# Local attention stacks: another order of calls on four engines, two one-column activations, and projection weights in six transfers

**Profile.** How to read it: one execution, slowest core, us unless ns; L and a number is a source line. 1 busy time by engine, 2 the same in 40 slices (tenths; PEclk the granted TensorE clock), 3 DMA queues, 4 the chain that set the end, 5 groups by cost and what they waited for, 6 DMA issues and landing times. The chain is left out here.

```text
span 1003.1 us, 24822 instructions; the slowest of 8 cores (993.2 to 1003.1 us)
## 1 busy us (share of the span) xinstructions
PE 855.3 (85%) x7416; PEld 597.5 (60%) x7471; DVE 653.0 (65%) x1606; ACT 530.4 (53%) x1041; POOL 503.4 (50%) x499
## 2 busy tenths in 40 slices
PE   4997669989899899998999986787778889878898
PEld 3775445666656666566566665456555656657566
DVE  4876567877888777887788873573556665633433
ACT  0343456876768768677686772342225556533221
POOL 6000488786787877878778780203035644500000
PEclk9999799999999999999999999998868878777899
DMA  8100032145225425215412130530502210200000
GB/s 261 53 10 9 11 73 44 39 95 132 44 44 146 81 44 144 48 39 120 111 39 49 40 75 2 148 107 6 182 1 37 38 23 17 38 2 1 1 1 11
DMA packets 139203, 59.30 MB, mean 59 GB/s; under 512 B 122913, under 2 KB 135714, under 8 KB 137922
## 3 DMA queue, kind: packets, MB, share of 16 engines
q1 hardware_dynamic: 139074, 57.71, 24.3%
HBM read 29.90 MB, written 0.52 MB: 30 GB/s over the span
## 5 line engine op out<-in xcount | busy, mean ns | idle before, releaser
L458 POOL TENSOR_TENSOR lo_rn<-lo_ssq,lo_power 128x8 f32<-128x8 f32 x96 | 169.9, 1774 | 16.8 <-DVE lo_ssq L558 16.1
L475 POOL TENSOR_TENSOR lo_t<-lo_qc,lo_table 128x256 f32<-128x256 f32 x192 | 149.0, 802 | 58.3 <-ACT lo_qc L797 49.1
L963 PE MATMUL bank<-lo_wqkv,lo_hT 128*128 128x512 f32 x288 | 143.0, 600 | 6.0 <-ACT lo_sq L805 3.8
L571 DVE TENSOR_TENSOR lo_t<-lo_qc,lo_table 128x512 f32<-128x512 f32 x96 | 74.9, 780 | 10.6 <-ACT lo_qc L797 7.5
L118 POOL MEMSET n_power<- 128x2 f32 x8 | 0.8, 101 | 155.9 <-POOLq L1266 81.4
L980 PE MATMUL bank<-ident_sb,lo_qr 128*128 128x128 f32 x384 | 60.8, 281 | 16.1 <-DVE lo_hu L676 10.9
L592 DVE TENSOR_TENSOR lo_qr<-lo_t,lo_rn 128x512 f32<-128x512 f32 x96 | 65.2, 688 | 13.5 <-POOL lo_t L487 12.2
L980 PEld LDWEIGHTS bank<-ident_sb,lo_qr 128*128 128x128 f32 x384 | 41.9, 142 | 52.7 <-issue 52.7
L487 POOL TENSOR_TENSOR lo_t<-lo_t 128x512 f32<-128x512 f32 x48 | 61.1, 1273 | 17.8 <-DVE lo_t L571 17.7
L549 DVE TENSOR_REDUCE lo_ssq<-lo_sq 128x8 f32<-128x512 f32 x96 | 64.1, 678 | 4.5 <-ACT lo_sq L805 4.5
L963 PEld LDWEIGHTS bank<-lo_wqkv,lo_hT 128*128 128x128 f32 x288 | 46.2, 190 | 30.0 <-issue 28.3
(11 more groups left out here) (345 smaller groups left out, 1940.6 us busy)
## 6 DMA issues: line engine op xcount, KB each, us to landing
lo_vw<-lo_vtok SPq DMA_DIRECT2D x180, 128.0 KB, 3.4
lo_wqkv<-in_lo_Wqkv_dram SPq DMA_DIRECT2D x6, 1536.0 KB, 7.9
rf_W<-in_rf_W_dram SPq DMA_DIRECT2D x2, 2048.0 KB, 10.5
lt_vw<-lt_vtok SPq DMA_DIRECT2D x28, 128.0 KB, 3.0
lo_wo<-in_lo_Wo_dram SPq DMA_DIRECT2D x6, 512.0 KB, 8.9
lo_w<-in_lo_W_dram SPq DMA_DIRECT2D x6, 341.0 KB, 7.1
lt_wqkv<-in_lt_Wqkv_dram SPq DMA_DIRECT2D x2, 768.0 KB, 6.7
lo_w<-in_lo_W_dram SPq DMA_DIRECT2D x6, 192.0 KB, 7.1
```

The lines of the kernel that those rows point to most:

```text
L458: pool.tensor_tensor(out=rn[:, n % 4, :], in0=ssq[:, n % 4, :], in1=power[:], op=ALU.pow)\
L475: last = pool.tensor_tensor(out=dst[:, :, o:o + 32], in0=src[:, :, s:s + 32], in1=table[:, i // SEQ % 2, u // 2, row, o:o + 32].unsqueeze( ...
L571: dve.tensor_tensor(out=fresh(t1[:, n % TB, :], HD), in0=fresh(qc[:, n % 4, :], HD), in1=table[:, i // SEQ % 2, t, row, :].unsqueeze(1).to ...
L963: pe.matmul(psum[bank][:], hT[:, i % 2, t * P:(t + 1) * P], wqkv[:, i // SEQ % 2, col:col + CW], start=True, stop=True).then_inc(qkv_ready ...
```

**Starting point.**

| what | before |
|---|---|
| time, median of three executions | 1007.08 us (1006.39 to 1008.9) |
| the profiled execution | 1004.65 us; span 1003.1 us, slowest of 8 cores (993.2 to 1003.1 us) |
| busy share of the span | PE 85%, PEld 60%, DVE 65%, ACT 53%, POOL 50% |
| 32-window stack, PE busy of 40 us | 36.52 from 340, 36.63 from 380, 36.49 from 420 us; granted clock 1.00 |
| the same stretches, other engines busy | DVE 31.42 to 32.46, ACT 28.77 to 29.01, POOL 31.15 to 31.91 us |
| one projection chunk on PE | two matmul records of 600 ns in the mean, about 1.0 us together |
| one square on ACT (sq); one activation of a single column elsewhere | 605 ns; 204 ns |
| ACT table load | 1283 ns; the first gate call and the next exponentials each have one |
| 64-window stack, one hidden product on PE | from 796.64 us for 3.37 us; the Gelu table load from 797.96 us for 1.28 us |
| transfer of one layer's projection weights | 1536 KB, 7.9 us to landing (median) |

**Reference program.**

```python
x = x + stack(layernorm(x))

def stack(x):
    for i in range(DEPTH):
        x = attn_layer(shift_tokens(x), Wqkv[i], q_scale[i], k_scale[i], Wo[i]) + x
        x = ffn_layer(shift_tokens(x), ln_g[i], ln_b[i], W1[i], b1[i], W2[i], b2[i]) + x
    return x

def attn_layer(x, Wqkv, qs, ksc, Wo):
    q, k, v = jnp.split(x @ Wqkv, 3, -1)
    q, k, v = (sh(q), sh(k), sh(v))          # heads of 64
    q, k = l2norm(q) * qs, l2norm(k) * ksc
    q = q * cos * scale + rotate_half(q) * sin * scale
    k = k * cos * inv + rotate_half(k) * sin * inv
    out = local_attention(q, k, v)           # a window sees itself and the window before it
    return out @ Wo

def ffn_layer(x, g, bln, W1, b1, W2, b2):
    a, gate = jnp.split(layer_norm(x, g, bln) @ W1 + b1, 2, -1)
    return a * jax.nn.gelu(gate, approximate=False) @ W2 + b2
```

**Patch.** The order of the calls in the loops of GpSimd, VectorE, ScalarE and TensorE is another one in both stacks, which share the code; the loops of three engines also begin at another call of the same cycle. ScalarE gets two calls on a single column in each iteration, one with Gelu ahead of `copy_fhT` and one with Exp after `copy_oT(i - 1, 1)`. The projection weights of a layer are loaded in six transfers of 512 columns (of 256 columns in the 64-window stack); inside the loop two of them are issued in the first iteration of the layer before, and four in its second, between the transfers of v.

```diff
--- before.py
+++ after.py
@@ -166,7 +166,7 @@
 
 
 
-    CLEARED, CONSTANTS = 8, 32
+    CLEARED, CONSTANTS, PARTS = 8, 32, 6
 
     def __init__(self, nc, ctx, name, W, H, depth, wts):
         def sb(n, shape, dt=F32):
@@ -197,15 +197,26 @@
         self.sd = sb("sd", [P, 2, 512])
         self.hu = sb("hu", [P, HCH, TOK])
         self.cleared, self.const_ld = sem("cleared"), sem("const_ld")
-        self.attn_w = [Count(sem(f"attn_w{w}"), 16 * 3) for w in range(2)]
+        self.attn_w = [Count(sem(f"attn_w{w}"), 16 * (2 + self.PARTS)) for w in range(2)]
         self.ffn_w = [Count(sem(f"ffn_w{w}"), 16 * 4) for w in range(2)]
 
-    def load_attn(self, sp, l):
+    def load_projection(self, sp, l, part):
+
+        s, n = l % 2, 3 * self.H * HD // self.PARTS
+        cols = slice(part * n, (part + 1) * n)
+        sp.dma_start(self.wqkv[:, s, cols], self.wts["Wqkv"][l][:, cols]).then_inc(self.attn_w[l % 2].sem, 16)
+
+    def load_output(self, sp, l):
 
         s, ld, wts = l % 2, self.attn_w[l % 2].sem, self.wts
-        sp.dma_start(self.wqkv[:, s], wts["Wqkv"][l]).then_inc(ld, 16)
         sp.dma_start(self.wo[:, s], wts["Wo"][l].rearrange("(a k) n -> k a n", k=P)).then_inc(ld, 16)
         sp.dma_start(self.scales[:, s], wts["qks"][l].partition_broadcast(P)).then_inc(ld, 16)
+
+    def load_attn(self, sp, l):
+
+        for part in range(self.PARTS):
+            self.load_projection(sp, l, part)
+        self.load_output(sp, l)
 
     def load_ffn(self, sp, l):
 
@@ -309,6 +320,7 @@
 
         norm = NormStream(nc, ctx, before, x, z, None, ident, psum)
         idle = sb("idle", [P, 1])
+        ready = [sb("ready_gelu", [P, 1]), sb("ready_exp", [P, 1])]
         table = sb("table", [P, 2, NT, 4, HD])
         maskb = sb("maskb", [P, 2, 512], BF16)
 
@@ -431,14 +443,23 @@
 
                 sp.wait_ge(cleared, own.CLEARED)
                 for i in range(N):
+                    l, first = i // SEQ + 1, i % SEQ == 0
+                    ahead = i >= SEQ and l < depth
                     load_vw(i, 0)
+                    if ahead and not first:
+                        own.load_projection(sp, l, 2)
+                        own.load_projection(sp, l, 3)
                     load_tail(i)
+                    if ahead and not first:
+                        own.load_projection(sp, l, 4)
                     load_vw(i, 1)
-                    l = i // SEQ + 1
-                    if i % SEQ == 0 and i and l < depth:
-
+                    if ahead and not first:
+                        own.load_projection(sp, l, 5)
+                    if ahead and first:
                         sp.wait_ge(y_ready.sem, y_ready.done(i - 1, NT - 1))
-                        own.load_attn(sp, l)
+                        own.load_output(sp, l)
+                        own.load_projection(sp, l, 0)
+                        own.load_projection(sp, l, 1)
                         sp.wait_ge(fy_ready.sem, fy_ready.done(i - 1))
                         sp.wait_ge(hu_ready.sem, hu_ready.done(i - 1, HCH - 1))
                         own.load_ffn(sp, l)
@@ -498,27 +519,27 @@
                         .then_inc(frs_ready.sem, 1)
 
                 for i in range(-1, N + 1):
+                    turn_half(i, 0, "q")
+                    turn_half(i, 0, "k")
+                    norms(i, 0, "q")
+                    norms(i, 0, "k")
+                    turn_half(i, 1, "q")
+                    summed_k(i, 0)
+                    norms(i, 1, "q")
+                    turn_half(i, 1, "k")
+                    turn_half(i, 2, "q")
+                    summed_k(i, 1)
+                    deviation(i - 1)
+                    norms(i, 1, "k")
+                    norms(i, 2, "q")
+                    turn_half(i, 2, "k")
+                    norms(i, 2, "k")
+                    summed_k(i, 2)
+                    turn_half(i, 3, "q")
+                    norms(i, 3, "q")
+                    norms(i, 3, "k")
                     turn_half(i, 3, "k")
                     summed_k(i, 3)
-                    turn_half(i + 1, 0, "q")
-                    turn_half(i + 1, 0, "k")
-                    norms(i + 1, 0, "q")
-                    summed_k(i + 1, 0)
-                    norms(i + 1, 0, "k")
-                    norms(i + 1, 1, "q")
-                    turn_half(i + 1, 1, "q")
-                    norms(i + 1, 1, "k")
-                    turn_half(i + 1, 1, "k")
-                    turn_half(i + 1, 2, "q")
-                    summed_k(i + 1, 1)
-                    deviation(i)
-                    norms(i + 1, 2, "q")
-                    norms(i + 1, 2, "k")
-                    turn_half(i + 1, 2, "k")
-                    turn_half(i + 1, 3, "q")
-                    summed_k(i + 1, 2)
-                    norms(i + 1, 3, "q")
-                    norms(i + 1, 3, "k")
             @block.vector
             def _(dve):
                 dve.wait_ge(cleared, own.CLEARED)
@@ -693,74 +714,74 @@
 
                 dve.wait_ge(mask_ready, 1)
                 for i in range(-1, N + 1):
-                    squares(i, 2, "q")
+                    straight(i, 0, "k")
+                    summed_q(i, 0)
+                    squares(i, 1, "q")
+                    scaled(i, 0, "q")
+                    reciprocals(i - 1, 3, 0)
+                    reciprocals(i - 1, 3, 1)
+                    floor(i, 1, "q")
+                    divided(i - 1, 3, 0)
+                    divided(i - 1, 3, 1)
+                    add_attention(i - 1, 0)
+                    scaled(i, 0, "k")
+                    straight(i, 1, "q")
+                    straight(i, 1, "k")
                     summed_q(i, 1)
                     add_attention(i - 1, 1)
+                    scaled(i, 1, "q")
+                    squares(i, 1, "k")
+                    feed_norm(i - 1)
+                    squares(i, 2, "q")
+                    floor(i, 1, "k")
+                    squares(i, 2, "k")
                     floor(i, 2, "q")
-                    feed_norm(i - 1)
-                    squares(i, 2, "k")
-                    scaled(i, 1, "q")
+                    straight(i, 2, "q")
+                    feed_scale(i - 1)
+                    floor(i, 2, "k")
                     scaled(i, 1, "k")
-                    feed_scale(i - 1)
-                    straight(i, 2, "q")
-                    floor(i, 2, "k")
+                    straight(i, 2, "k")
                     summed_q(i, 2)
+                    row_max(i, 0)
                     squares(i, 3, "q")
+                    subtract(i, 0)
                     scaled(i, 2, "q")
-                    straight(i, 2, "k")
+                    floor(i, 3, "q")
+                    straight(i, 3, "q")
+                    feed_hidden(i - 1)
                     squares(i, 3, "k")
-                    row_max(i, 0)
-                    floor(i, 3, "q")
-                    subtract(i, 0)
-                    feed_hidden(i - 1)
                     row_max(i, 1)
+                    floor(i, 3, "k")
                     subtract(i, 1)
                     scaled(i, 2, "k")
-                    floor(i, 3, "k")
-                    straight(i, 3, "q")
                     summed_q(i, 3)
                     scaled(i, 3, "q")
+                    straight(i, 3, "k")
                     reciprocals(i, 0, 0)
+                    divided(i, 0, 0)
                     reciprocals(i, 0, 1)
-                    straight(i, 3, "k")
                     add_feed(i - 1)
-                    divided(i, 0, 0)
                     divided(i, 0, 1)
                     scaled(i, 3, "k")
+                    row_max(i, 2)
+                    reciprocals(i, 1, 0)
+                    subtract(i, 2)
                     if (i + 1) % SEQ == 0 and i + 1 >= SEQ and has(i + 1):
                         tables((i + 1) // SEQ)
-                    row_max(i, 2)
-                    reciprocals(i, 1, 0)
                     reciprocals(i, 1, 1)
-                    subtract(i, 2)
                     divided(i, 1, 0)
                     divided(i, 1, 1)
+                    row_max(i, 3)
+                    subtract(i, 3)
+                    squares(i + 1, 0, "q")
+                    reciprocals(i, 2, 0)
+                    floor(i + 1, 0, "q")
+                    divided(i, 2, 0)
+                    reciprocals(i, 2, 1)
+                    squares(i + 1, 0, "k")
+                    divided(i, 2, 1)
+                    floor(i + 1, 0, "k")
                     straight(i + 1, 0, "q")
-                    squares(i + 1, 0, "q")
-                    row_max(i, 3)
-                    floor(i + 1, 0, "q")
-                    subtract(i, 3)
-                    squares(i + 1, 0, "k")
-                    floor(i + 1, 0, "k")
-                    summed_q(i + 1, 0)
-                    straight(i + 1, 0, "k")
-                    reciprocals(i, 2, 0)
-                    reciprocals(i, 2, 1)
-                    divided(i, 2, 0)
```

(114 more changed lines are left out.)

**Estimate beforehand.** TensorE was taken to bound the 32-window stack, busy 36.49 to 36.63 of 40 us. The terms -9 + 4 - 2 gave -7 us, a forecast of 1000 us, between 988 and 1012 us.

**Outcome.** Run time went down by 1.2%.

The changed kernel took 997.1 us (median of six executions, 991.5 to 1009.3), the kernel before 1006.7 us (median of six, 999.6 to 1013.8). The ratio is 0.988, with a 95% interval of 0.983 to 0.992: about 12 us faster. It says more than the two medians, 9.6 us apart, because ratios here leave out slow executions, in which the cores of one die show a lower granted clock than the others (three of the six of the changed kernel).

The account below looks back on a forecast made before the run.

Parts of the forecast that it names:

- The two covers: 32-window stack: projection chunks cover both waits for the residual sums, 0.55 and 0.22 us an iteration, 9 us over twelve.
- What came back in the loop: 32-window stack: ScalarE work moved ahead of the gates delays their product 0.36 us an iteration, returning 4 of the 9 us.
- its rival: 32-window stack: table load delays normed copy and hidden product 1.2 us an iteration, or P loses cover; 1012 us, slower 0.26.
- The early Gelu load in the 32-window stack: Claimed to bring nothing: the load keeps its 1.28 us in the same full ScalarE stretch.
- moving the table load gains little in that stack: 64-window stack: the hidden product outlasts the Gelu load, so loading the table earlier gains little.
- the covered shift wait: 64-window stack: the wait ahead of the token shift is 2.2 us, and covering it gives 2 us.
- The transfers: Smaller projection weight transfers land far ahead of use; counted as zero.

**Why the prediction was right, and which of its terms were off.**

The forecast was 1000 us, 7 us less than before, within 988 to 1012 us. Measured were 997.1 us, against 1006.7 us before. Direction and size of the whole are right, the size partly by luck: three terms of the sum were off and offset each other. The two covers were worth twice what they were taken for, more of it came back, and by other waits, and in the 64-window stack the gain came from TensorE's clock, which the sum left out.

**Main cause, first part: two chunks moved on TensorE.** TensorE bounds the 32-window stack, busy for 36.5 of 40 us before the change, and a projection chunk now stands in each of its two waits for the residual sum, which VectorE adds up. With the chunk ahead of the token shift moved back alone, the ordinary interval from one iteration to the next (41.2 us before the change) grew from 40.4 to 41.6 us and that stack from 447.0 to 456.5 us; with both moved back to 41.9 and 461.4 us, and the whole kernel was 2.1% slower than before the change (1.0 to 3.2%). The prediction named this mechanism and took it as 0.77 us an iteration, by the two recorded waits of 0.55 and 0.22 us. That term was mis-sized: the two covers are worth 1.2 + 0.3 = 1.5 us in the changed kernel. A recorded wait is counted from the modelled end of the matmul before it. A covered projection is followed by a matmul that starts 1.78 us after it, 0.17 us ahead of that modelled end; with nothing between the projection and the shift, the moved chunk also starts 0.19 us later, and TensorE waits 0.34 us an iteration for a PSUM bank that ScalarE has not freed. The Trainium skill, "Perfetto Trace Analysis", section "Summary: the profiler window per engine type", states that a TensorE record ends at an estimated end; the trace agrees, with a next start ahead of the recorded end.

**What came back in the loop.** The prediction let ScalarE return 0.36 us an iteration, by a later hidden product of the feed-forward layer. The size was off, and so was the place: TensorE waits 0.69 us for the normed copy (ScalarE's copy of the normed feed-forward input), which now stands behind the 1.28 us Gelu table load, and 0.24 us for the copied q, while its wait for the hidden product fell from 0.97 to 0.80 us and that for the copied P from 0.51 to 0.25 us. The prediction had this delay of the normed copy only as its rival, at 1.2 us. Net, ordinary iterations went from 41.2 to 40.4 us, twice the 0.4 us that the sum implied.

**What came back in two iterations.** Eleven times 0.8 us would be 9 us; the stack gained 4.5 us, close to the 5 us of the forecast (9 less 4), but not for the reason given. The first and the last of its intervals gained only 0.4 and 0.3 us. The sixth and the eighth took 41.6 and 43.3 us in the median of the eight cores, 4.1 us above the ordinary ones together, where before they took 41.4 and 42.5 us, 1.5 us above. In them TensorE stands still for up to 1.6 and 3.3 us with no releaser named in the profile. The transfers in the trace point to one: between the first and the twelfth normed copy, on all cores of all eight kernels, TensorE stands still like this 94 times for more than 0.4 us, and each time it goes on 1.2 to 1.6 us after the end of a 16 KB packet of the queue listed as "q8 instruction" (of its 2232 waits of that length that have a named releaser, 3% end so). By this timing it waits there for its next instructions. On three cores of the changed kernel the granted clock also fell to 0.50 right behind the stretch in the eighth interval; these took 44.4 to 46.9 us, the other five 41.4 to 43.3 us. The prediction had no such term. Why the instructions come late at these calls stays open; the weights in a single transfer left this as it was (42.2 to 44.9 us in the eighth).

**The early Gelu load in the 32-window stack.** It was forecast to bring nothing there, and that held: without the two calls the iteration took 40.3 us. It trades a wait of 0.7 us for the normed copy against a wait for the hidden product of 1.5 instead of 0.8 us. In the order before, the two calls alone cost 0.5 us an iteration (41.7 us). The trace also has the price of a table switch: the last gate ends at 388.76 us, the load runs from 388.78 us for 1.28 us, and the exponentials start at 390.07 us, so 1.31 us in all. The Trainium skill, "ScalarE: Activation LUTs", section "What ACT_TABLE_LOAD costs", gives about 1283 ns for the load, which the trace confirms, and another 1380 ns of draining, about 2.66 us in all; here no drain stands on either side of the load, and the measurement decides.

**Main cause, second part: the clock in the tail of the 64-window stack.** The step that failed is that moving the table load gains little in that stack, with 2 us from the covered shift wait alone. The recorded shift wait did shrink by 1.7 us, but the first two intervals took 68.0 us together with the shift covered and with it bare, so no run shows these 2 us in the time. The three intervals went from 103.6 to 98.0 us, and about 4 us of that is the last one, from 33.8 to 34.5 us on six cores down to 29.6 to 30.4 us on all eight. It is not the chain of the tail that got shorter: before, TensorE's granted clock was 0.65 and then 0.50 in the last 20 us ahead of the stack's last normed copy, after, 1.00 and then 0.83. Taking out the two one-column calls alone brought 0.68 and 0.50 and 34.2 us back on six cores, and the whole kernel to 1005 us. Filling TensorE's waits in that tail with dummy products, still without the calls, held the clock at 1.00 and gave 30.5 us on all eight cores. So the gain of that interval is the clock. The Trainium skill, "TensorE: Matmul & The Clock Gate", section "What's actually happening", states that a gate sets TensorE's clock by how busy the engine has been; the trace agrees, with 0.50 in the waiting tail and 1.00 in the filled one.

What makes the clock stay up in the changed kernel is not shown. The calls shorten TensorE's waits for the hidden product and the copied k just ahead of the tail (0.49 to 0.18 and 0.19 us), but these waits do not decide it: with the calls in place and only the chunk ahead of the shift moved back, they were as short on one of the cores, and the clock fell to 0.50 on all eight, with a last interval of 33.7 to 34.0 us. With both chunks moved back it was 29.6 to 31.9 us on seven cores, with the old order and the calls two cores held the full clock (97.9 us for the three intervals) and four did not (100.8 to 102.4 us), and in the kernel before, without the calls, two cores had the short interval (31.0 and 29.8 us). So the calls are neither enough for it nor needed. Nor does the gain always last to the end: from the third normed copy to the end the changed kernel took 122.7 us on four cores and 128.1 us on the four others, whose clock was lower behind the stack (0.91 against 0.99); without the calls it was 128.2 us on five cores.

**The transfers.** Counted as zero, and that is what they are: with one transfer for a layer's projection weights the time was 994.9 us, 0.989 of before (0.982 to 0.996), and the intervals were the same.

Not settled: why taking out the calls costs 8 us in the time of the slowest core where the 64-window stack accounts for some 5, and why the filled tail, which restores the stack to 99.0 us, left the time at 1002.5 us. In its profiled execution two cores lost 10 us in the untouched sublayers behind, at a granted clock of 0.87 against 0.98 or 0.99 on the others. The time from the fourth normed copy to the end was 92 to 103 us in all these kernels. No run moves the two chunks alone in the kernel before, so whether the new orders of the other engines help the covers is open too; by themselves they do not gain, as the ordinary interval with one cover left was already longer than before (41.6 against 41.2 us).

**What to carry to other kernels.**

Where one engine bounds a loop and waits for a short chain through another engine, put an independent call of that engine into the wait; its worth is read from the starts of the calls around it, since the recorded wait can show less than half (0.55 us against 1.2 us here). A table load moved early into a full stretch of ScalarE delays what stands behind it (here the normed copy, for which TensorE then waited 0.7 us). At the end of a stage, where TensorE begins to wait on every call, look at its granted clock first: here dummy products in the waits were worth 3.7 us on the stage, though a lower clock in the next stages can take such a gain away again (128.1 against 122.7 us to the end).

**What the runs showed of the hardware that was not expected.**

The last interval of the 64-window stack took 34.2 us or 30.5 us by the granted clock alone, with 30 extra matmuls in the faster one. Which of two cores keeps the clock can differ with identical code: with the calls in the old order, two cores kept it and four did not. A change a whole iteration ahead can matter too: one exchanged pair of calls, which does not occur in the last iteration, brought the low clock back there on all eight cores. And TensorE stood still for 0.5 to 3.3 us at the same call of the 32-window stack, about 480 us, with no releaser named, in the kernel before, in the changed one and with the transfers in one piece or the calls left out. Its timing makes it a wait for instructions: all 94 such stretches over 0.4 us in that stack, on all cores of the eight kernels, ended 1.2 to 1.6 us after a 16 KB packet of the instruction queue.
